# Issuing the output transfers from ScalarE instead of SyncE, and four-image pieces in two of the four blocks of the last stage

## The chip, the cores and the metric

The kernel runs on all 8 cores of one Trainium2 chip. Its time is the device time of the slowest core in microseconds (us). Each core has its own engines: TensorE (PE, matmul), VectorE (DVE), ScalarE (ACT), GpSimd (POOL) and SyncE (SP), which here only issues transfers. The DMA engines, 16 to a core, carry out what any of them issues.

## The reference

The input `x` has 32 images of 128 channels and 56 x 56 pixels, in float32. The layer is a residual block of two quantized convolutions:

```
identity = x
out = _qconv(x, w1)          # 3 x 3, padding 1; input and weights rounded to 8 bits by their largest magnitude
out = relu(_bn(out, gamma1, beta1))
out = _qconv(out, w2)
out = _bn(out, gamma2, beta2)
return relu(out + identity)
```

`_bn` takes the mean and variance of each channel over all images and pixels. So nothing of the final output can be computed before the second convolution is done for all 32 images.

## The kernel before

Every core computes the first convolution for all 128 output channels and all images, and the second for its own 16 output channels. It goes in four stages.

Stage A loads all images and finds their largest magnitude (VectorE). Stage B is the first convolution: ScalarE rounds the pixels, TensorE multiplies, GpSimd and VectorE add the parts, and VectorE takes statistics. 17 of the 32 results are spilled to memory and 15 stay in the ring of image buffers in SBUF. Stage C is the second convolution in 32 steps: VectorE and ScalarE each turn one half of a first result into 8-bit values, TensorE multiplies, VectorE takes the statistics of the result and copies it out of PSUM (the last six stay there). SyncE loads the spilled results again and then the core's own channels of `x`, in four blocks of eight images (`own_loaded`).

Stage D is the stage that the change touches. An image of the output is here 128 partitions x 392 floats (`N2`), 196 KB. A list, `PIECES_D`, cuts the 32 images into pieces `(block, first image, images)`. The first block goes in pieces of 1, 1, 2, 2, 1 and 1 images, the other three in pieces of 2 images, so 18 pieces in all. For every piece, in this order:

- VectorE (line 911) computes x + scale2 * y2 in place over the block of `x` and increments `sum_done`;
- ScalarE (line 638) waits for `sum_done`, computes Relu(. + shift2) in place and increments `relu_done`;
- SyncE (line 379) waits for `relu_done` and issues the transfer to `out`, which adds 16 to `out_stored` when it has landed.

At the end SyncE waits until `out_stored` has the count of all pieces. In the trace this last wait stands at line 132. Nothing else is done in this stage: TensorE and GpSimd are finished. VectorE computes `shift2`, which ScalarE's first piece needs, behind its own first piece (line 815). Each of the three engines works its list of pieces in order; only the semaphores tie them together. The queues of SyncE and of ScalarE both feed the core's 16 DMA engines. ScalarE issues transfers of its own only at the very start of the kernel, the six loads of lines 564 to 569.

Of the kernel before, what the change touches and what calls it, by code (L numbers as in the profile page):

```python
# [17 lines left out]
HW = H * W  # L18
# [33 lines left out]
N2 = (H // BV) * (W // BH)  # L52
TAILS, TAIL = 3, 4
YB = HW // N2
HELD_X = 880
XE = 7
YPARTS = B // YB
# [6 lines left out]
def image_at(p):  # L64

    return (B - SLOTS + p) % B


def slot_b(p):
    return (B - SLOTS + p) % SLOTS  # L70


def place_at(r):

    return (B - SLOTS + r) % B
# [32 lines left out]
Y2_BANKS = 6  # L108

PIECES_D = [(0, 0, 1), (0, 1, 1), (0, 2, 2), (0, 4, 2), (0, 6, 1), (0, 7, 1)]  # L110
PIECES_D += [(k, lo, 2) for k in range(1, YPARTS) for lo in range(0, YB, 2)]


def build_program(nc):
# [13 lines left out]
    out = nc.dram_tensor("out", (P, B * N2), F32, kind="ExternalOutput").ap()  # L128
# [3 lines left out]
    with ExitStack() as ctx:  # L132
# [3 lines left out]
        def sem(name):  # L136
            return ctx.enter_context(nc.semaphore(name))
# [66 lines left out]
        def v(name, count=1):  # L204
            k = names.index(name)
            return numbers[:, k:k + count]
# [13 lines left out]
        out_stored = sem("out_stored")  # L220
# [37 lines left out]
        relu_done = sem("relu_done")  # L258
# [14 lines left out]
        def piece_x(piece):  # L273
            k, lo, n = piece
            if k == 0 and lo == XE - 1:
                return x_last
            if k == 0 and lo < XE:
                return taps_and_x[:, lo * N2:(lo + n) * N2]
            return ring[:, X_SLOT[k], lo * N2:(lo + n) * N2]
# [36 lines left out]
        @block.sync  # L316
        def _(sp):

            for a in range(B):
                j = a % SLOTS  # L320
                if a >= SLOTS:
                    sp.wait_ge(range_found, a - SLOTS + 1)
                elif j == SLOTS - 1:
                    sp.wait_ge(w_ready, 1 + BH)
                if a < B - TAILS:
                    sp.dma_start(ring[:, j, :], x_d[:, a, :]).then_inc(x_loaded[j], 16)
                else:
                    for k in range(TAIL):
                        part = slice(k * HW // TAIL, (k + 1) * HW // TAIL)
                        done = x_loaded[j] if k == TAIL - 1 else tail_loaded[a - B + TAILS][k]  # L330
                        sp.dma_start(ring[:, j, part], x_d[:, a, part]).then_inc(done, 16)

            def next_x(p):
                j = slot_b(p)
                sp.wait_ge(stored[j], (p // SLOTS + 1) * 16)
                sp.wait_ge(aggregated, p + 1)
                sp.dma_start(ring[:, j, :], x_d[:, image_at(p + SLOTS), :]).then_inc(x_loaded[j], 16)

            for p in range(B - SLOTS):
                sp.wait_ge(combined, (p + 1) * CH)  # L340
                sp.dma_start(y1_d[:, p, :], ring[:, slot_b(p), :]).then_inc(stored[slot_b(p)], 16)
                if p > 0:
                    next_x(p - 1)
            next_x(B - SLOTS - 1)
            sp.dma_start(x_held, x_own[:, TAPS * P // 2:(XE - 1) * N2]).then_inc(early_loaded, 16)
            sp.wait_ge(shared_done, B * CH)
            sp.dma_start(ident, diagonal).then_inc(ident_loaded, 16)
            sp.dma_start(same_place, same_channel).then_inc(par_loaded[2], 16)
            sp.dma_start(x_last, x_own[:, (XE - 1) * N2:XE * N2]).then_inc(early_loaded, 16)
            sp.wait_ge(combined, B * CH - 1)  # L350
            sp.dma_start(ring[:, SLOTS, 0:6 * CN2], y1_d[:, place_at(SLOTS), 0:6 * CN2]).then_inc(x_loaded[SLOTS], 16)
            sp.wait_ge(own_done, B * CH)
            sp.dma_start(x_early, x_own[:, 0:TAPS * P // 2]).then_inc(early_loaded, 16)
            sp.wait_ge(combined, B * CH)
            sp.dma_start(ring[:, SLOTS, 6 * CN2:KEPT], y1_d[:, place_at(SLOTS), 6 * CN2:KEPT]).then_inc(x_loaded[SLOTS], 16)
            sp.wait_ge(aggregated, B)
            sp.dma_start(ring[:, SLOTS, KEPT:HW], y1_d[:, place_at(SLOTS), KEPT:HW]).then_inc(x_loaded[SLOTS], 16)

            for r in range(SLOTS + 1, B):
                j = SLOT_C[r]  # L360
                if r == SLOTS + 1:
                    sp.wait_ge(odd_rows_read, AFTER_C[r] + 1)
                    sp.dma_start(ring[:, j, HW // 2:HW], y1_d[:, place_at(r), HW // 2:HW]).then_inc(x_loaded[j], 16)
                    sp.wait_ge(even_rows_read, AFTER_C[r] + 1)
                    sp.dma_start(ring[:, j, 0:HW // 2], y1_d[:, place_at(r), 0:HW // 2]).then_inc(x_loaded[j], 16)
                    continue
                sp.wait_ge(even_rows_read, AFTER_C[r] + 1)
                sp.wait_ge(odd_rows_read, AFTER_C[r] + 1)
                sp.dma_start(ring[:, j, :], y1_d[:, place_at(r), :]).then_inc(x_loaded[j], 16)
            for k in range(YPARTS):  # L370
                sp.wait_ge(even_rows_read, X_AFTER[k] + 1)
                sp.wait_ge(odd_rows_read, X_AFTER[k] + 1)
                lo = XE * N2 if k == 0 else 0
                sp.dma_start(ring[:, X_SLOT[k], lo:HW], x_own[:, k * HW + lo:(k + 1) * HW]).then_inc(own_loaded[k], 16)

            for n, (k, lo, images) in enumerate(PIECES_D):
                sp.wait_ge(relu_done, n + 1)
                at = k * HW + lo * N2
                sp.dma_start(out[:, at:at + images * N2], piece_x(PIECES_D[n])).then_inc(out_stored, 16)
            sp.wait_ge(out_stored, len(PIECES_D) * 16)  # L380


# [180 lines left out]
        def _(act):  # L563
# [71 lines left out]
            for n, piece in enumerate(PIECES_D):  # L635
                act.wait_ge(sum_done, n + 1)
                here = piece_x(piece)
                nc.scalar.activation(here, here, ACT.Relu, bias=v("shift2")).then_inc(relu_done, 1)  # L638


        @block.vector
# [305 lines left out]
```

## Time and profile before

| | us |
|---|---|
| median of three runs | 596.8 (596.0 to 596.84) |
| the profiled execution | 594.81 |
| its span on the slowest core (core 2) | 593.0 |
| spans of the eight cores | 589.3 to 593.0 |
| busy on core 2: VectorE, TensorE matmul, GpSimd, ScalarE | 509.9, 396.9, 286.5, 269.6 |

The span runs from the first to the last instruction on a core; some 1.8 us of the execution lie outside it. Engine busy time is the sum of an engine's instructions, and issuing a transfer isn't counted in it; the issues stand in the rows as SPq and ACTq, the queues of those engines.

### The profile page before, as it was taken

How to read it: one execution, taken by the hardware profiler on the slowest of the kernel's cores; microseconds unless marked ns; L12 is line 12 of the kernel's file. 1: busy time of each engine (PE TensorE's matmuls, PEld its weight loads, DVE VectorE, ACT ScalarE, POOL GpSimd, SP SyncE). 2: the span in 40 equal slices, each digit the busy share in tenths (PEclk: the TensorE clock that was granted, in tenths of full speed). 3: DMA queues.
4: the chain of work that ended last, by engine and by line, in shares of the span. 5: the costliest groups of instructions: out<-in, count | busy, mean ns of one | idle time of the engine just before them, and what ended most of it. 6: DMA issues, size and time to landing. Idle time of an engine off the chain costs nothing.

```text
span 593.0 us, 10756 instructions; the slowest of 8 cores (589.3 to 593.0 us)
## 1 busy us (share of the span) xinstructions
PE 396.9 (67%) x4314; PEld 303.2 (51%) x4314; DVE 509.9 (86%) x836; ACT 269.6 (45%) x254; POOL 286.5 (48%) x268
## 2 busy tenths in 40 slices
PE   0000000000699999999999999999999997887610
PEld 0000000000367877888787778878777675565400
DVE  1189998677989999999999999999999986786484
ACT  0000000000056666575666657566665485676455
POOL 4000000000069999999999999999999500000000
PEclk9999999999999999999999999999999999999965
DMA  8999999999705999999999980000000399999988
GB/s 246 333 341 344 343 340 347 342 339 334 250 15 197 279 312 336 315 349 320 348 322 333 327 281 2 1 2 1 1 2 2 75 317 338 338 341 341 337 323 292
DMA packets 18481, 148.33 MB, mean 250 GB/s; under 512 B 2176, under 2 KB 3712, under 8 KB 8064
## 3 DMA queue, kind: packets, MB, share of 16 engines
q1 hardware_dynamic: 17568, 146.26, 73.8%
q10 hardware_dynamic: 864, 1.39, 0.9%
q8 instruction: 34, 0.56, 0.4%
q14 instruction: 15, 0.12, 0.1%
HBM read 113.92 MB, written 33.72 MB: 249 GB/s over the span
## 4 chain that ended last, share of the span: by engine, by line
DVE 53%; DMA 22%; issue 12%; PE 8%; ACT 3%; SPq 0%; POOL 0%; ACTq 0%; DVEq 0%
DVE ring L786 17%; DVE ring L779 15%; DMA ring<-x 11%; DVE ring L700 9%; DMA ring<-y_spill 7%; PE psum L551 6%; DVE u L755 6%; DMA ring<-gamma_rows 4%; ACT ring L638 2%; DVE by_image L800 1%; PE psum L450 1%; ACT q L629 1%; DVE by_image L779 1%; DVE taps_and_x L911 1%; DVE q L766 0%
## 5 line engine op out<-in xcount | busy, mean ns | idle before, releaser
L409 POOL TENSOR_TENSOR ring<-ring 128x392 f32<-128x392 f32 (+1 forms) x128 | 188.2, 1471 | 24.4 <-ACT ring L607 15.7
L584 ACT ACTIVATE q<-ring,numbers 128x1680 uint16<-128x1680 f32 (+1 forms) x62 | 105.5, 1702 | 119.4 <-DVE numbers L743 119.4
L517 PE MATMUL psum<-q,taps_and_x 128*128 128x196 f16 x1512 | 153.6, 249 | 0.1
L607 ACT COPY ring<-psum 128x588 f32<-128x588 f32 (+1 forms) x128 | 92.7, 724 | 111.3 <-PE psum L505 66.8
L390 POOL TENSOR_TENSOR ring<-q 128x420 f16<-128x420 f16 (+1 forms) x65 | 59.8, 920 | 159.5 <-DVE q L766 159.5
L517 PEld LDWEIGHTS psum<-q,taps_and_x 128*128 128x128 f16 x1512 | 132.9, 96 | 0.3 <-DVE by_image L779 0.3
L786 DVE BATCH_NORM_STATS2 ring<-ring 128x6 f32<-128x392 f32 x252 | 129.2, 551 | 0.1
L779 DVE CUSTOM_DVE_ANT_0 ring<-psum,ring 128x784 f32<-128x784 f32 x128 | 122.4, 956 | 2.0 <-POOL ring L409 1.9
L700 DVE TENSOR_REDUCE ring<-ring 128x1 f32<-128x3136 f32 x29 | 97.8, 3414 | 14.5 <-DMA ring<-x 14.5
L450 PE MATMUL psum<-w_t 128*128 128x384 f16 x92 | 18.9, 349 | 110.2 <-DVE ring L737 109.6
L470 PE MATMUL psum<-u,taps_and_x 128*128 128x392 f16 x256 | 86.2, 337 | 0.2 <-DVE u L755 0.2
L551 PE MATMUL psum<-q,w_t 128*32 128x392 f16 x1536 | 72.5, 342 | 16.5 <-issue 13.1
L470 PE MATMUL psum<-q,taps_and_x 128*128 128x392 f16 x268 | 79.7, 338 | 0.0
L629 ACT ACTIVATE q<-ring,numbers 128x1568 uint16<-128x1568 f32 x32 | 57.9, 1813 | 33.0 <-PE psum L551 23.9
L551 PEld LDWEIGHTS psum<-q,w_t 128*32 128x32 f16 x1536 | 52.7, 96 | 36.3 <-issue 24.1
L450 PEld LDWEIGHTS psum<-w_t 128*128 128x128 f16 x92 | 8.6, 103 | 119.9 <-issue 110.5
L755 DVE TENSOR_TENSOR u<-q 128x812 f16<-128x812 f16 (+1 forms) x65 | 63.7, 980 | 0.1
L881 DVE TENSOR_SCALAR q<-ring,numbers 128x1568 uint16<-128x1568 f32 x32 | 35.1, 1100 | 25.1 <-PE psum L551 17.0
L468 PE MATMUL psum<-q,taps_and_x 128*128 128x392 f16 x134 | 45.3, 338 | 0.0
L468 PE MATMUL psum<-u,taps_and_x 128*128 128x392 f16 x128 | 43.1, 337 | 0.0
L499 PE MATMUL psum<-ring,taps_and_x 128*128 128x196 f16 x256 | 42.2, 246 | 0.0
L499 PEld LDWEIGHTS psum<-ring,taps_and_x 128*128 128x128 f16 x256 | 24.5, 96 | 21.5
(104 smaller groups left out, 284.2 us busy)
## 6 DMA issues: line engine op xcount, KB each, us to landing
ring<-x SPq DMA_DIRECT2D x46, 1568.0 KB, 35.8
y_spill<-ring SPq DMA_DIRECT2D x17, 1568.0 KB, 15.0
ring<-y_spill SPq DMA_DIRECT2D x15, 1568.0 KB, 26.2
ring<-x SPq DMA_DIRECT2D x12, 392.0 KB, 25.7
ring<-x_own SPq DMA_DIRECT2D x3, 1568.0 KB, 41.0
out<-ring SPq DMA_DIRECT2D x12, 392.0 KB, 4.8
ring<-y_spill SPq DMA_DIRECT2D x2, 784.0 KB, 9.0
ring<-w ACTq DMA_DIRECT2D x2, 576.0 KB, 20.8
```

The lines of the kernel that those rows point to most:

```text
L409: nc.gpsimd.tensor_tensor(here[:, 0:2 * rows].rearrange("p (r k) n -> p r k n", k=2), here[:, 2:4].rearrange("p (r k) n -> p r k n", r=1). ...
L468: return pe.matmul(out, weights, crossed, start=start, stop=stop)
L470: return pe.matmul(out, weights, both, start=start, stop=stop)
L499: mm = pe.matmul(shared_psum[:, g % 2, 2], w1_t[:, 5 * k + 1, :], v12[:, half, at + k:at + k + CP, :], start=(k == 0), stop=(k == 1))
L517: mm = pe.matmul(bank, w1_t[:, ODD_ROW * row + 5 * k + weight, :], rows(c, row + 2 * k)[:, :, AT_COL[at_col]:AT_COL[at_col] + W2], start=( ...
L551: mm = pe.matmul(psum[32 * row:32 * row + 32, r % Y2_BANKS, 0:N2], w2_t[:, ky, dx, :, :].rearrange("p k o -> p (k o)"), q[:, r % 2, first: ...
L584: nc.scalar.activation(pixels(p, lo, hi), pixels_in(p, lo, hi), ACT.Identity, bias=v("raised"), scale=v("x_steps")).then_inc(q_ready, 1)
L607: nc.scalar.copy(shared[:, g % 2, 2:2 + parts], shared_psum[:, g % 2, 0:parts]).then_inc(shared_out, 1)
L700: nc.vector.tensor_reduce(x_max[:, a:a + 1], ring[:, a % SLOTS, :], AX.X, ALU.max, apply_absolute_value=True).then_inc(range_found, 1)
L755: nc.vector.tensor_tensor(u[:, h, lo:hi, :], q[:, p % 2, first + 2 * lo:first + 2 * hi - 1:2, :], q[:, p % 2, first + 1 + 2 * lo:first + 2 ...
L779: nc.vector.tensor_tensor_reduce(y1_chunk(g), own_psum[:, g % 2], shared[:, g % 2, 0:4], 1.0, LOWEST, ALU.add, ALU.max, tops[:, g:g + 1]). ...
L786: op = nc.vector.bn_stats(stats[:, p % 2, 2 * c + e, :], y1_chunk(g)[:, 2 * e:2 * e + 2, :])
```

## The change

The loop that issues the output transfers leaves SyncE's program. ScalarE issues each one itself, directly behind the Relu of the piece, after a wait for that Relu's own increment. SyncE keeps the final wait. In `PIECES_D`, block 0 and the last block stay as they are; blocks 1 and 2 go in two pieces of four images each instead of four pieces of two. So there are 14 pieces instead of 18. VectorE's and ScalarE's instructions of those blocks have 1568 elements per partition instead of 784.

```diff
 PIECES_D = [(0, 0, 1), (0, 1, 1), (0, 2, 2), (0, 4, 2), (0, 6, 1), (0, 7, 1)]
-PIECES_D += [(k, lo, 2) for k in range(1, YPARTS) for lo in range(0, YB, 2)]
+PIECES_D += [(k, lo, 4) for k in range(1, YPARTS - 1) for lo in range(0, YB, 4)]
+PIECES_D += [(YPARTS - 1, lo, 2) for lo in range(0, YB, 2)]
@@ SyncE
-            for n, (k, lo, images) in enumerate(PIECES_D):
-                sp.wait_ge(relu_done, n + 1)
-                at = k * HW + lo * N2
-                sp.dma_start(out[:, at:at + images * N2], piece_x(PIECES_D[n])).then_inc(out_stored, 16)
             sp.wait_ge(out_stored, len(PIECES_D) * 16)
@@ ScalarE
                 act.wait_ge(sum_done, n + 1)
                 here = piece_x(piece)
                 nc.scalar.activation(here, here, ACT.Relu, bias=v("shift2")).then_inc(relu_done, 1)
+                k, lo, images = piece
+                at = k * HW + lo * N2
+                act.wait_ge(relu_done, n + 1)
+                act.dma_start(out[:, at:at + images * N2], here).then_inc(out_stored, 16)
```

## Rows read from the trace of the kernel before

**Rows 1.** The chain of waits on core 2, its end: start us, us, what
```profile
574.64 0.02 issue
574.66 11.34 ACT ring L638 x12
```

**Rows 2.** Stage D on core 2 by line and shape: count, busy us, mean ns, idle before
```profile
L638 ACT ACTIVATE ring<-ring,numbers 128x784 f32<-128x784 f32 x12 | 11.3, 948 | 0.0
L638 ACT ACTIVATE taps_and_x<-taps_and_x,numbers 128x392 f32<-128x392 f32 x2 | 1.2, 622 | 1.8 <-DVE numbers L815 1.8
L638 ACT ACTIVATE ring<-ring,numbers 128x392 f32<-128x392 f32 x1 | 0.6, 605 | 0.0
L911 DVE SCALAR_TENSOR_TENSOR ring<-ring,numbers 128x784 f32<-128x784 f32 x9 | 8.6, 1026 | 0.0
L911 DVE SCALAR_TENSOR_TENSOR ring<-ring,numbers 128x392 f32<-128x392 f32 x1 | 0.6, 619 | 0.0
```

**Rows 3.** Core 2, timeline of this stage: start us, us, engine, line
```profile
570.22 1.16 ACT L638 ACTIVATE taps_and_x<-taps_and_x,numbers 128x392 f32<-128x392 f32 x2 [1.76 <-DVE numbers L815]
...
573.07 9.13 DVE L911 SCALAR_TENSOR_TENSOR ring<-ring,numbers 128x392 f32<-128x392 f32 x10
573.50 0.61 ACT L638 ACTIVATE u<-u,numbers 128x392 f32<-128x392 f32 x1
...
574.13 0.33 SPq L379 DMA_DIRECT2D out<-u  x1
```

**Rows 4.** The output transfers' issues on core 2, line 379: ns each, then landing
```profile
L379 SPq DMA_DIRECT2D out<-ring x13: 332/333/875, 574.6 to 586.0; - x13
DMA to landing us min/median/max: 2.4/4.1/6.6
```

**Rows 5.** Waits of SyncE's queue on core 2 at the end
```profile
SPq L379 <- ACT ring L638: 6.6, 12, 0.6
SPq L132 <- DMA out<-ring: 6.2, 1, 6.2
```

**Rows 6.** Core 2 by stretch: us, busy by engine, clock, DMA share, GB/s
```profile
570.00:574.00 4.00, 0.00 (x0) 0.00 (x0) 4.00 (x7) 3.46 (x5) 0.00 (x0) 0.50 0.67 267
574.00:590.00 16.00, 0.00 (x0) 0.00 (x0) 11.02 (x12) 11.96 (x14) 0.00 (x0) 0.50 1.01 364
```

**Rows 7.** Transfers of core 2 from 569 to 593 us: 40 slices, then median landing
```profile
GB/s 376 251 272 230 240 374 193 274 402 395 376 363 361 376 374 371 384 350 392 340 376 345 345 340 355 366 340 335 361 371 392 403 403 397 220 73 37 26 10 0
out<-taps_and_x SPq DMA_DIRECT2D x2, 392.0 KB, 3.2
```

**Rows 8.** Spans of the cores with the two latest ends
```profile
core 2: 593.0 us, clock 0.979
core 4: 592.7 us, clock 0.975
```

**Rows 9.** Core 4, timeline from 571 us: start us, us, engine, line
```profile
571.34 2.51 DVE L911 SCALAR_TENSOR_TENSOR taps_and_x<-ring,numbers,taps_and_x 128x392 f32<-128x392 f32 x3
571.46 1.16 ACT L638 ACTIVATE taps_and_x<-taps_and_x,numbers 128x392 f32<-128x392 f32 x2 [1.76 <-DVE numbers L815]
```

**Rows 10.** Core 4, issues of line 379, their landing, and the last wait
```profile
L379 SPq DMA_DIRECT2D out<-ring x13: 332/333/481, 575.9 to 587.3; - x13
DMA to landing us min/median/max: 2.4/3.8/5.0
...
SPq L132 <- DMA out<-ring: 4.6, 1, 4.6
```

**Rows 11.** ScalarE at the kernel's start, core 2, timeline
```profile
0.75 0.41 ACTq L564 DMA_DIRECT2D ring<-w  x1
1.18 0.45 ACTq L565 DMA_DIRECT2D pars<-par  x1
1.66 0.45 ACTq L566 DMA_DIRECT2D u<-diagonal  x1
2.14 1.27 ACTq L567 DMA_DIRECT2D ring<-gamma_rows  x1
3.44 0.52 ACTq L568 DMA_DIRECT2D ring<-w  x1
4.00 0.56 ACTq L569 DMA_DIRECT2D ring<-w_own  x1
4.59 1.28 ACT L571 ACT_TABLE_LOAD   x1 [4.59 <-issue]
```

**Rows 12.** SyncE issuing on core 2: the first loads (ns), then two later ones
```profile
L326 SPq DMA_DIRECT2D ring<-x x29: 328/3688/11864, 0.7 to 98.8; - x29
...
466.94 0.33 SPq L347 DMA_DIRECT2D u<-diagonal  x1
467.32 0.43 SPq L348 DMA_DIRECT2D u<-same_channel  x1
```

## The prediction

> **What bounds the kernel now.** I read the chain of waits first, from its end. On core 2, the slowest, it ends in twelve Relus of two images, 11.34 us without a gap [rows 1], and behind them lies the last transfer. I then read that stage by line and shape. A Relu of two images takes 948 ns, VectorE's sum of the same piece 1026 ns (the ten pieces from 573.07 us on, one of them of a single image, take 9.13 us [rows 3]: they overlap a little, and VectorE delivers a piece of two every 0.95 us), and ScalarE has no idle time before the `ring` pieces [rows 2]. So the two engines run in step.
>
> Third, the queues. SyncE holds each issue 333 ns, the last begins at 586.0 us, and landings take from 2.4 to 6.6 us [rows 4]. SyncE waits 6.2 us for the last of them [rows 5]: 586.0 + 0.33 + 6.2 = 592.5, and the span ends at 593.0 [rows 8]. Fourth, the stretches: from 574 to 590 us the DMA engines are full (share 1.01) and move 364 GB/s, while from 570 to 574 they stood at 0.67 [rows 6]. So on core 2 the stage is bound by the transfers: a piece of two images (401 KB) needs 401 / 364 = 1.10 us of them and comes every 0.95 us. The queue grows, and the last landing takes 6.6 us, where an early one of the same size took 3.2 [rows 7]. About 3.4 us of core 2's end are backlog.
>
> Fifth, I compared the cores, as the time is that of the latest. Core 4 ends only 0.3 us before core 2 [rows 8], but in another way: it starts its first Relu at 571.46 us [rows 9], 1.2 us later than core 2 (570.22 [rows 3]), issues its last transfer at 587.3, and has at most 5.0 us of landing [rows 10]. It has less backlog and a later start. This matters below.
>
> **The change, part by part.** *SyncE's loop goes.* SyncE had 6.6 us of waiting between issues in the `ring` pieces [rows 5], and was never the late one, so its loop going saves nothing.
>
> *ScalarE's holds come.* After each Relu it now waits for the Relu's own increment, then issues, and only then takes the next Relu. Queued behind the issue on ScalarE is the whole rest of the list, and the DMA engines wait for that. The trace of before has no issue between two Relus, so I bound it. From below: SyncE's issue takes 0.33 us [rows 4], one that follows another at once 0.43 us [rows 12], and between a Relu and SyncE's issue lie 0.02 us (573.50 + 0.61 to 574.13 [rows 3]); with the 0.03 us that lie between ScalarE's issues and its next instruction [rows 11] that is 0.38 us at the least, if the record tells the whole hold. It seems to: ScalarE's last issue at the start begins at 4.00, takes 0.56, and the next instruction on the engine, a table load, starts at 4.59 [rows 11]. So the issue does keep ScalarE's own work waiting. From above: ScalarE's six issues at the start took 0.41, 0.45, 0.45, 1.27, 0.52 and 0.56 us [rows 11], so 0.5 to 0.6 us with the gaps. At that time SyncE was issuing too, which it won't here; but even the first, 0.41, was longer than SyncE's 0.33. The nearest rows are SyncE's in this stage and that 0.41: 0.38 and 0.46 us with gaps. I take 0.42 us. If the recorded issue should not delay the next Relu at all, the hold would be some 0.05 us; that end is the second rival's.
>
> The Trainium skill, "DMA: Bandwidth & Descriptors", section "Issuing engines are not separate DMA queues", says that transfers from any engine end on the same 16 DMA engines, and that the issuing engine only pays a time for starting them which is usually small beside the transfer. By this rule the change of issuer would be worth nothing. In this case 0.42 us stands beside a transfer of 1.10 us and in series with a Relu of 0.95 us; so the rule's "small" does not fit the rows of this stage, and I give it the chance of the second rival.
>
> *The pieces.* A Relu costs 605 ns for 392 elements and 948 for 784 [rows 2]: 0.343 us more for each further image. Four images: 0.948 + 2 x 0.343 = 1.63 us, 0.26 less than two pieces of two. ScalarE's busy time becomes 4 x 0.614 (mean of 622 and 605) + 6 x 0.948 + 4 x 1.63 = 2.46 + 5.69 + 6.52 = 14.67 us (before 2.46 + 14 x 0.948 = 15.73). The pieces also save four holds; 13 lie between the Relus. VectorE needs (1.026 - 0.619) = 0.41 us per further image, so about 1.8 us for a piece of four. ScalarE needs 1.63 + 0.42 = 2.05 us, so VectorE stays ahead; the first piece of four is summed some 2 us before ScalarE comes to it. ScalarE's 0.3 us of idle time behind the second piece is covered by the holds.
>
> *The sum on core 4.* Start 571.46 + 14.67 + 13 x 0.42 (5.46) + 0.02 = 591.6 us for the last issue, against 587.3: 4.3 us later. What is given back is the backlog. With the holds a piece of two images comes every 1.37 us, slower than the DMA engines take it (1.10). A piece of four comes every 2.05 us and needs 2.21, so four of them build 0.6 us of backlog, and the last block drains it by 3 x 0.27 = 0.8 us. The last landing is then the unqueued 3.2 us instead of 5.0. Core 4: 591.6 + 3.2 + 0.4 (587.3 + 5.0 to its end at 592.7) = 595.2 us. For core 2 the same sum starts 1.24 us sooner and gives 594.0, one us over its 593.0: it loses most of its 6.6 us of landing. The cores with early starts and long landings hardly change; the slowest core is now the one that starts this stage last, core 4, and the span grows from 593.0 to 595.2, by 2.2 us.
>
> The profiled execution took 594.81 us, so it becomes 597.0. The runs shown have a median of 596.8, 2.0 us above the profiled one; I carry the difference over to it: **599.0 us**.
>
> The bounds of this case: a hold of 0.35 us gives 13 x 0.07 = 0.9 less, with a landing 0.2 shorter 597.9. A hold of 0.55 gives 1.7 more, and a last landing that is still queued (4.5 us instead of 3.2) 1.3 more: 602.0. The point at which the change costs nothing on core 4 lies at 593.0 = 571.46 + 14.67 + 13 h + 3.6, so h = 0.25 us, which is below every issue in the rows.
>
> **The rivals.**
>
> *Transfers stay the bound* (no change). If the hold is some 0.05 us, ScalarE is done with its last Relu at 571.5 + 0.3 + 14.67 + 0.65 = 587.1 on core 4, as now, the DMA engines stay full at 364 GB/s, and their bytes set the end: 596.8, or up to 598.0 with a hold near 0.35 and a start that is less late. For it: 16 us at share 1.01 [rows 6], and the skill's rule above. Against it: the table load behind the issue [rows 11].
>
> *Faster: larger transfers on full DMA engines.* The place is blocks 1 and 2 and what queues behind them. Rows of 6.3 KB per partition instead of 3.1, and four transfers fewer, could move at the 403 GB/s that the fastest slices of the stage show [rows 7] instead of 364. For the 6.42 MB of the output that is 17.6 - 15.9 = 1.7 us: 595.1. It decides only while pieces come faster than they are moved, so with a hold under 0.15 us (0.95 + 0.15 = 1.10). Against it: the slices of 403 are single ones and the pieces then were all of two images.
>
> *Much slower: ScalarE's issues cost what they cost at the start.* With a hold of 0.6 us and one of 1.27 among them [rows 11], 13 x 0.18 + 0.8 = 3.1 us come on top: 602.1, and up to 604 with two. For it: those are the only issues of this engine in the trace. Against it: SyncE was issuing at the same time and held single issues up to 11.9 us [rows 12], as its queue was full, and in this stage SyncE's longest was 0.875 [rows 4].
>
> **How the numbers follow.** Forecast, 599.0 (597.9 to 602.0): 0.57. Transfers stay the bound (596.2 to 598.0): 0.20. Faster by larger transfers (595.1): 0.11. Much slower (602.0 to 604): 0.12. Something near 0.2%, 1.2 us, is what a measurement of this kernel can tell from no change. The forecast's own range and the much slower case lie above 598.0, less 0.01 of the edge: slower 0.68. The second case gives 0.20 and the edge: same 0.21. Faster 0.11. The range of 8 in 10 takes the first two cases and the lower half of the fourth: 596.2 to 602.5.
>
> **What would show each step.** The hold: in ScalarE's timeline of the stage, gaps of about 0.42 us between Relus with an ACTq issue of 0.33 to 0.41 us in each; gaps under 0.25 would make the forecast wrong. The four-image Relu: 1.63 us. The bound: the DMA share of the stage falls from 1.01 to about 0.85, with idle slices in its first 8 us, and the last wait for landing is about 3 us on every core instead of 4.6 to 6.2. The last issue comes about 20.1 us after the first Relu (15.8 before on core 2). The slowest core is the one with the latest first Relu. If the last landing is still 5 us or more, the backlog was not given back; if the share stays at 1.0 and the landings get shorter while the span falls, the faster rival holds.

## The result: 0.24% slower, as forecast in direction, with the last landing mis-sized

The changed kernel takes 598.05 us (median of ten runs, 596.64 to 598.81) against 596.48 us for the kernel before (ten runs, 596.0 to 597.02). The ratio is 1.0024, with a 95% interval of 1.0016 to 1.0032: 1.4 us slower. The forecast was slower by 2.2 us, 599.0 us; 598.05 lies just above the lower bound of its range, 597.9.

The profiled execution took 597.77 us. Its slowest core is core 6. This is the end of its chain of waits (start us, us, what), which answers to [rows 1]:

```profile
588.79 0.02 issue
588.82 0.34 ACTq L639
589.15 0.05 issue
589.20 0.96 ACT ring L635
590.16 0.02 issue
590.18 0.34 ACTq L639
590.52 0.05 issue
590.57 0.96 ACT ring L635
591.52 0.02 issue
591.54 0.34 ACTq L639
591.88 0.05 issue
591.93 0.95 ACT ring L635
```

Before, the chain ended in one stretch of Relus without a gap. Now there is a hold between each two: 0.02 us from the Relu's end to the issue, 0.34 us of issue, 0.05 us to the next Relu, 0.41 us in all (0.42 by the starts in the timeline). It stands in series with the Relus, in the chain that sets the end.

The same stage by line and shape (count, busy us, mean ns, idle before and who ended it), for [rows 2], and then the issues (ns, min/median/max) with their landing, for [rows 4]:

```profile
L635 ACT ACTIVATE ring<-ring,numbers 128x1568 f32<-128x1568 f32 x4 | 6.4, 1602 | 1.7 <-ACT ring L635 1.2 <-DVE ring L912 0.4
L635 ACT ACTIVATE ring<-ring,numbers 128x784 f32<-128x784 f32 x4 | 3.8, 947 | 1.7 <-ACT ring L635 1.7
L912 DVE SCALAR_TENSOR_TENSOR ring<-ring,numbers 128x1568 f32<-128x1568 f32 x4 | 7.1, 1845 | 0.0
...
L639 ACTq DMA_DIRECT2D out<-ring x9: 338/338/339, 579.4 to 592.9; - x9
DMA to landing us min/median/max: 2.2/2.9/4.2
```

ScalarE had no idle time before its `ring` pieces; now it idles 1.7 us before four of them and again 1.7 before the next four. What ended that idle time is mostly put down to ScalarE's own earlier Relu, because the issue waited for it; the issue itself is in the queue's row (ACTq). VectorE has no idle time, and it stays ahead: the gap of 0.4 us that is put down to it is as long as the others and has its issue in it. The longest landing is 4.2 us, where core 2 had 6.6 and core 4 had 5.0.

The stretches of core 6 (us, busy by engine, clock, DMA share, GB/s), for [rows 6]:

```profile
572.00:576.00 4.00, 0.00 (x0) 0.00 (x0) 3.98 (x7) 2.19 (x3) 0.00 (x0) 0.50 0.55 219
576.00:580.00 4.00, 0.00 (x0) 0.00 (x0) 4.00 (x4) 2.42 (x4) 0.00 (x0) 0.50 0.66 254
580.00:584.00 4.00, 0.00 (x0) 0.00 (x0) 4.00 (x3) 3.17 (x3) 0.00 (x0) 0.50 0.61 243
584.00:588.00 4.00, 0.00 (x0) 0.00 (x0) 3.15 (x4) 3.17 (x3) 0.00 (x0) 0.50 0.96 389
588.00:592.00 4.00, 0.00 (x0) 0.00 (x0) 0.00 (x0) 2.75 (x4) 0.00 (x0) 0.50 1.00 370
```

The DMA engines stand at 0.55 to 0.66 for the first twelve microseconds of the stage. Before, they were full from about its fifth microsecond on. Now they fill only as the four large pieces go out.

Finally, the first Relu of core 6, for [rows 9]:

```profile
572.86 0.62 ACT L635 ACTIVATE taps_and_x<-taps_and_x,numbers 128x392 f32<-128x392 f32 x1 [1.76 <-DVE numbers L816]
```

The span grew from 592.7 us (core 4 of before) to 595.9, by 3.2 us, but 1.4 us of this is the start of the stage: 572.86 against 571.46. All work ahead of the stage is the same in both kernels, and another profiled execution of the changed kernel (`e8_changed_again`, below) has its slowest core start at 570.95, on another chip. So the start of the latest core moves by some 2 us between executions, and two profiled times must not be subtracted. The stage itself, from the first Relu to the end of the span, took 21.24 us on core 4 before and 23.04 on core 6 after: 1.8 us more.

To keep the start out of it, I measured that length on all eight cores of each profile and took the mean. The first part runs from the first Relu to the start of the last issue, the second from there to the end of the span (the last landing and some 0.4 us).

| kernel | to last issue | to the end | stage | ratio to before (95%) |
|---|---|---|---|---|
| before | 15.83 | 6.91 | 22.74 | |
| changed | 20.13 | 3.56 | 23.70 | 1.0024 (1.0016 to 1.0032) |
| e8_changed_again | 20.11 | 3.24 | 23.35 | 1.0021 (1.0010 to 1.0032) |
| e1_issue_only | 23.07 | 3.08 | 26.14 | 1.0064 (1.0051 to 1.0077) |
| e2_pieces_only | 15.87 | 6.65 | 22.52 | 0.9994 (0.9984 to 1.0005) |
| e10_pieces_only_again | 15.86 | 6.21 | 22.07 | 0.9995 (0.9986 to 1.0004) |
| e3_wait_only | 16.16 | 6.03 | 22.18 | 0.9997 (0.9987 to 1.0006) |
| e4_one_behind | 16.02 | 6.64 | 22.66 | 1.0003 (0.9993 to 1.0013) |
| e5_two_issues | 27.97 | 2.58 | 30.54 | 1.0131 (1.0117 to 1.0146) |
| e6_four_holds | 16.89 | 5.25 | 22.14 | 0.9991 (0.9981 to 1.0002) |
| e7_thirteen_pieces | 19.45 | 4.11 | 23.56 | 1.0022 (1.0013 to 1.0031) |
| e9_open_with_two | 15.44 | 6.49 | 21.93 | 0.9989 (0.9980 to 0.9998) |

Each ratio is against the kernel before on the same chip, but the profiles of the experiments come from three chips (e1 to e4; e5 to e8; e9 and e10), and none of them has a profile of the kernel before. The stage column is therefore compared across chips, and the ratio decides.

In the changed kernel the last issue moves 4.3 us later and 3.3 us come back in the last landing. On the mean core the stage is 0.96 us longer; on cores that start late, with little backlog before, more. That is the pattern of the prediction. The means of the same kernel in two profiles differ by 0.35 to 0.45 us, so smaller differences in the stage column say nothing. The parts up to the last issue of the same kernel differ by 0.02 us at most, so that column can be read finely.

### The profile page after: what moved, and what is told of

Its sections match the earlier page's. It is cut to its first block, busy times and chain, and to the rows that moved or that the text cites. A ratio compares the mean times of both kernels' runs of the same rounds, so it can differ in the third digit from the quotient of the medians.

```text
span 595.9 us, 10744 instructions; the slowest of 8 cores (589.4 to 595.9 us)
## 1 busy us (share of the span) xinstructions
PE 399.2 (67%) x4314; PEld 303.4 (51%) x4314; DVE 509.4 (85%) x832; ACT 268.7 (45%) x250; POOL 286.5 (48%) x268
## 4 chain that ended last, share of the span: by engine, by line
DVE 46%; DMA 27%; issue 12%; PE 9%; ACT 3%; ACTq 1%; POOL 0%; DVEq 0%
DVE ring L787 17%; DMA ring<-x 16%; DVE ring L780 15%; DMA ring<-y_spill 7%; PE psum L548 7%; DVE u L756 6%; DMA ring<-gamma_rows 5%; DVE ring L701 3%; PE psum L447 2%; ACT ring L635 2%; DVE by_image L801 1%; ACT q L626 1%; DVE by_image L780 1%; ACTq L639 1%; DVE taps_and_x L912 1%
## 5 line engine op out<-in xcount | busy, mean ns | idle before, releaser
L548 PE MATMUL psum<-q,w_t 128*32 128x392 f16 x1536 | 73.7, 345 | 16.1 <-issue 10.1
```

What stands on the lines that cost most here:

```text
L548: mm = pe.matmul(psum[32 * row:32 * row + 32, r % Y2_BANKS, 0:N2], w2_t[:, ky, dx, :, :].rearrange("p k o -> p (k o)"), q[:, r % 2, first: ...
```

## The experiments

**Which half of the change costs.** The first experiment takes the new issuer and leaves the old pieces:

```diff
-PIECES_D += [(k, lo, 4) for k in range(1, YPARTS - 1) for lo in range(0, YB, 4)]
-PIECES_D += [(YPARTS - 1, lo, 2) for lo in range(0, YB, 2)]
+PIECES_D += [(k, lo, 2) for k in range(1, YPARTS) for lo in range(0, YB, 2)]
```

> ScalarE issues as in the changed kernel, but all 18 pieces of before stay. Theory (the holds on ScalarE set the end): 17 holds of 0.41 us and 15.8 us of Relus, so the last issue comes 22.7 us after the first Relu (20.05 in the changed kernel), and with an unqueued last landing of about 2.5 us the ratio to before is 1.006 to 1.008. Rival A (the pieces of four are what costs): ratio 1.000. Rival B (the issue is free and the DMA engines bound the stage): 1.000 to 1.002, last issue at 16 to 18 us.

Measured: 1.0064 (1.0051 to 1.0077), last issue 23.07 us after the first Relu in the mean: 22.9 to 23.1 on seven cores and 23.7 on core 7, where one early issue took 1.19 us instead of 0.34. The holds are now more in number and ScalarE's two-image pieces come every 1.36 us. Its issues and landings on the slowest core, and its Relus:

```profile
L638 ACTq DMA_DIRECT2D out<-ring x13: 338/338/339, 583.2 to 599.6; - x13
DMA to landing us min/median/max: 2.0/2.6/3.4
...
L634 ACT ACTIVATE ring<-ring,numbers 128x784 f32<-128x784 f32 x12 | 11.4, 948 | 5.0 <-ACT ring L634 3.7 <-DVE ring L911 1.2
```

There are 5.0 us of idle time before twelve Relus, 0.42 each (part of it is put down to VectorE, though each gap holds an issue), and no landing is over 3.4 us: nothing queues any more, and nothing is left to give back. The last landing is 2.64 to 2.73 us on all eight cores, whether their first Relu starts at 570.95 or at 576.66: that is what a transfer of two images takes with nothing queued ahead of it. The larger pieces, then, soften the change; they don't cost. The second experiment takes the other half: SyncE's loop of before with the new `PIECES_D`.

> SyncE issues as before, with the 14 pieces of the changed kernel. Theory: the DMA engines stay full, the last issue comes 15 to 16 us after the first Relu, ratio 1.000 (0.998 to 1.001). Rival A (the pieces of four cost): 1.002. Rival C (larger transfers move faster, 400 GB/s instead of 364): 0.997 to 0.998.

Measured: 0.9994 (0.9984 to 1.0005), and 0.9995 when run again. The last issue comes 15.87 us after the first Relu. The transfers' half alone is no loss, and a gain in time is not shown. But the transfers do move faster. These are two stretches of 4 us of the slowest core (us, busy by engine, clock, DMA share, GB/s): some 8 to 12 us behind the first Relu in the kernel before, and then, in this one, the stretch ahead of it and the same one:

```profile
578.00:582.00 4.00, 0.00 (x0) 0.00 (x0) 4.00 (x5) 4.00 (x5) 0.00 (x0) 0.50 1.03 366
...
579.00:583.00 4.00, 0.00 (x0) 0.00 (x0) 4.00 (x3) 2.98 (x3) 0.00 (x0) 0.50 0.84 320
583.00:587.00 4.00, 0.00 (x0) 0.00 (x0) 4.00 (x4) 3.68 (x4) 0.00 (x0) 0.50 1.04 403
```

With the DMA engines full in both kernels, they move 403 GB/s while the large pieces go out, against 366. All eight cores show it from 8 to 12 us behind their first Relu: 352 to 380 GB/s before, 398 to 414 here; from 16 to 20 us, with the two-image pieces of the last block, it is 333 to 387 here. By an estimate from these rows, the 16 images in large pieces (3.2 MB) need 0.8 us less of the DMA engines so. But just ahead of that the share is 0.84 where it was full before, some 0.7 us of 4 lost: ScalarE waits 0.86 us for VectorE's first sum of four images, and the first large transfer can start only when its Relu of 1.60 us is done. The two about cancel. Whether the longer rows, the smaller number of transfers or the dip just ahead makes the difference, no run separates.

> SyncE issues, 14 pieces, once more, to see whether the 0.9994 of the first run of this kernel is a gain. Theory: the DMA engines are full for most of the stage in either kernel and 6.42 MB at 364 GB/s set its length, so ratio 1.000 (0.999 to 1.0005). Rival C (fewer, larger transfers move faster): 0.9985 or less, and a stage shorter by 0.8 us or more than the 22.7 us of the kernel before in the mean of the cores.

Both ratios lie within the theory's range (0.999 to 1.0005), and rival C's 0.9985 is just at the edge of the intervals (they begin at 0.9984 and 0.9986). The stage of 22.07 us is 0.7 us shorter than the 22.74 of before, but the first run of the same kernel gave 22.52. The large pieces move at 400 to 416 GB/s here too, so the faster rate of rival C is there, but not its gain in time. A gain of 0.05% is possible and none is shown; one of 0.15% is unlikely.

**Wait or issue.** Here SyncE issues, and ScalarE only waits:

```diff
                 nc.scalar.activation(here, here, ACT.Relu, bias=v("shift2")).then_inc(relu_done, 1)
+                act.wait_ge(relu_done, n + 1)
```

> SyncE issues, 14 pieces, and ScalarE only waits for its own Relu after each, without issuing. Theory: of the gap of 0.41 us between Relus the wait is some 0.03 to 0.07 us and the issue 0.34, so ScalarE's last Relu ends under 1 us later than without the wait and the ratio is 1.000 to 1.001. Rival (the drained engine, not the issue, is the hold): gaps of 0.3 us or more stay, last issue 19 to 20 us after the first Relu, ratio 1.002.

Measured: 0.9997 (0.9987 to 1.0006). ScalarE's last Relu ends 16.13 us after the first began, against 15.51 without the wait: 0.62 us for thirteen gaps, 0.05 us each in the mean. That mean hides two cases. Between the large pieces VectorE sets the pace (1.76 us from start to start) with the wait and without, so there the wait costs nothing. In the last block ScalarE sets it. Its four Relus there, in e2_pieces_only and then with the wait:

```profile
L639 ACT ACTIVATE ring<-ring,numbers 128x784 f32<-128x784 f32 x4 | 3.5, 934 | 0.0
...
L639 ACT ACTIVATE ring<-ring,numbers 128x784 f32<-128x784 f32 x4 | 3.8, 948 | 0.1
```

Without a wait four Relus of 0.93 us fill only 3.5 us: each starts 0.09 us before the one ahead of it has ended, every 0.84 us. With the wait they start every 0.98 us, and in the changed kernel every 1.36. So, where ScalarE sets the pace, the wait costs 0.14 us of a hold of 0.52, and the issue 0.38. Both stand in series.

**Is it the place of the issue, or the queue?** The same 14 transfers from ScalarE's queue, each behind the next piece's Relu:

```diff
             for n, piece in enumerate(PIECES_D):
                 ...
-                act.wait_ge(relu_done, n + 1)
-                act.dma_start(out[:, at:at + images * N2], here).then_inc(out_stored, 16)
+                if n > 0:
+                    issue_out(n - 1)
+            issue_out(len(PIECES_D) - 1)
```

Here `issue_out(n)` waits until `relu_done` is n + 1 and issues piece n; its definition is left out.

> ScalarE issues, 14 pieces, but each transfer is issued behind the following Relu instead of behind its own. Theory: the issue then runs while the engine computes, the gaps of 0.41 us vanish, the last issue comes 16 to 17 us after the first Relu, the DMA engines are full again (share near 1.0), ratio 1.000 to 1.002, with every piece issued about a Relu later. Rival (transfers from ScalarE's queue are slower, or the issue holds the computing part too): gaps of 0.35 us or more stay, or the share stays near 0.85, ratio 1.002 to 1.004.

Measured: 1.0003 (0.9993 to 1.0013). First three rows from ScalarE's timeline in the large pieces of core 1, then the `ring` issues of core 6, the slowest, and a stretch of it:

```profile
585.42 1.60 ACT L641 ACTIVATE ring<-ring,numbers 128x1568 f32<-128x1568 f32 x1 [0.16 <-DVE ring L917]
585.42 0.34 ACTq L635 DMA_DIRECT2D out<-ring  x1
587.18 1.60 ACT L641 ACTIVATE ring<-ring,numbers 128x1568 f32<-128x1568 f32 x1 [0.16 <-DVE ring L917]
...
L635 ACTq DMA_DIRECT2D out<-ring x9: 338/459/1159, 580.7 to 591.6; - x9
...
579.00:595.00 16.00, 0.00 (x0) 0.00 (x0) 10.74 (x8) 11.07 (x10) 0.00 (x0) 0.50 0.99 356
```

The issue of 0.34 us begins together with the next Relu, at 585.42, and lies beside it. The gap of 0.16 us between the large pieces is a wait for VectorE, as in e2_pieces_only. The DMA engines are full again (0.99), and the last issue comes after 16.02 us. So transfers from ScalarE's queue are not slower; the order was what cost, an issue that waits for the Relu just before it and so stands between two Relus.

The issues of this kernel are not all short, though. On core 6 they go up to 1.17 us, on core 7 up to 1.46 us, and the last three take 0.8 to 1.2 us on every core. SyncE's last three do the same in e2_pieces_only (0.75 to 1.15 us). Both follow four large transfers that are still queued; in the kernel before, with as long a queue of two-image pieces, the last three took 0.33 to 0.55 us, so a long queue alone doesn't explain it. An issue that lasts longer than the Relu beside it still delays the next Relu: on core 3 one of 1.12 us leaves a gap of 0.68. In all, ScalarE's last Relu ends 15.64 to 15.94 us after the first began, against 15.51 with SyncE issuing: up to 0.4 us, which the backlog hides.

**Twice the issues.** Each piece goes in two transfers of half its columns:

```diff
-                act.dma_start(out[:, at:at + images * N2], here).then_inc(out_stored, 16)
+                mid = images * N2 // 2
+                act.dma_start(out[:, at:at + mid], here[:, 0:mid]).then_inc(out_stored, 16)
+                act.dma_start(out[:, at + mid:at + 2 * mid], here[:, mid:2 * mid]).then_inc(out_stored, 16)
```

> The changed kernel, but ScalarE issues each piece as two transfers of half its columns, one right behind the other: 28 issues, 14 of them added. Theory (time held on ScalarE sets the end): each added issue holds it 0.39 to 0.48 us more, so the last issue comes 5.5 to 6.7 us later, 25.6 to 26.8 us after the first Relu, and the ratio to before is 1.010 to 1.014. Rival B (the DMA engines set the end and the holds matter little): at most 1.004.

Measured: 1.0131 (1.0117 to 1.0146), within what was expected, but the last issue comes 7.8 us later in the mean (7.7 on core 5, the slowest), not 5.5 to 6.7. The second issues on the slowest core:

```profile
L640 ACTq DMA_DIRECT2D out<-ring x9: 338/338/339, 581.2 to 598.8; - x9
L641 ACTq DMA_DIRECT2D out<-ring x9: 338/453/480, 581.6 to 599.2; - x9
L641 ACTq DMA_DIRECT2D out<-taps_and_x x4: 452/452/1260, 572.5 to 578.6; - x4
```

A first issue takes 0.338 us, one right behind another 0.453, and one took 1.26. That is no single case: the second issue of the first piece took 0.90 to 1.26 us on each of the eight cores, and on core 3 three issues took over 1 us. The hold grows from 0.41 to 0.90: 13 x 0.49 = 6.4 us, 0.4 for the second issue of the last pair, and 0.8 for the one long issue make 7.6. The time follows the holds, and the DMA engines, with the same bytes, don't set it (rival B's 1.004 is excluded).

**Four holds only.** ScalarE issues the four pieces of four images, SyncE the rest:

```diff
             for n, (k, lo, images) in enumerate(PIECES_D):
+                if images == 4:
+                    continue
                 sp.wait_ge(relu_done, n + 1)
```

> 14 pieces; ScalarE issues only the four pieces of four images, SyncE the other ten. Theory: a hold costs nothing while pieces still come about as fast as the DMA engines take them (1.60 + 0.41 = 2.01 us against 2.21), and VectorE's pace of 1.77 us hides part of it; the last issue comes about 16.8 us after the first Relu, the stage takes 22.5 us in the mean of the cores as with SyncE alone, ratio 0.999 to 1.001. Rival (each hold comes out at the end wherever it stands): the stage takes 24 us, ratio 1.002 to 1.003.

Measured: 0.9991 (0.9981 to 1.0002), last issue after 16.89 us, stage 22.14 us. These are ScalarE's large pieces and, from its timeline on the slowest core, one hold among them:

```profile
L641 ACT ACTIVATE ring<-ring,numbers 128x1568 f32<-128x1568 f32 x4 | 6.4, 1602 | 2.1 <-DVE ring L919 1.3 <-ACT ring L641 0.8
...
580.31 0.35 ACTq L646 DMA_DIRECT2D out<-ring  x1
580.71 1.60 ACT L641 ACTIVATE ring<-ring,numbers 128x1568 f32<-128x1568 f32 x1 [0.43 <-ACT ring L641]
```

The four holds are there at full size and the last issue is 1.0 us later than in e2_pieces_only, but the second part shrinks by 1.4 us (5.25 against 6.65). So these holds cost nothing in time, and the rival's 24 us is excluded. The reason expected, that pieces come every 2.02 us and the DMA engines need 2.21 for one, is not shown: 2.21 was worked out from the 364 GB/s of the two-image pieces, and at the 397 GB/s that the large ones move at in this kernel (mean of the cores, 8 to 12 us behind the first Relu, share 0.98) one needs 2.02 us. What the numbers do show is that 5.25 us behind the last issue is still well above the 2.6 to 3.1 us of a kernel without a queue, so a last issue that comes 1.0 us later is hidden by the backlog that is left. Whether four holds between two-image pieces would be hidden as well was not tested.

**One hold fewer.** The last block goes in pieces of 2, 4 and 2:

```diff
-PIECES_D += [(YPARTS - 1, lo, 2) for lo in range(0, YB, 2)]
+PIECES_D += [(YPARTS - 1, 0, 2), (YPARTS - 1, 2, 4), (YPARTS - 1, 6, 2)]
```

> The changed kernel with the last block in pieces of 2, 4 and 2 images: 13 pieces. Theory: one hold (0.41 us) and one Relu's fixed part (0.3 us) less, last issue 19.35 us after the first Relu (20.05 in the changed kernel), a last landing at most 0.3 us longer, ratio 1.0010 to 1.0018. Rival (a large transfer near the end queues ahead of the last one and gives it back): last landing 1 us longer or more, ratio 1.002 to 1.003.

> The changed kernel as it is, beside the three others on one chip, as their base: 1.0024 expected (1.0016 to 1.0032), last issue 20.05 us after the first Relu.

Measured: 1.0022 (1.0013 to 1.0031) against 1.0021 for the unchanged base beside it. The last issue comes 0.66 us sooner (19.45 against 20.11), as expected, but the part behind it is 0.87 us longer (4.11 against 3.24). So the gain was not measured (1.0010 to 1.0018 was expected, and the interval reaches into that), and the rival comes nearer: the large transfer second to last queues ahead of the last one and gives back the 0.66 us. The rival had asked for 1 us.

**A version that beats both?** SyncE issues, and the first block opens with one piece of two images:

```diff
-PIECES_D = [(0, 0, 1), (0, 1, 1), (0, 2, 2), (0, 4, 2), (0, 6, 1), (0, 7, 1)]
+PIECES_D = [(0, 0, 2), (0, 2, 2), (0, 4, 2), (0, 6, 1), (0, 7, 1)]
```

> SyncE issues, and the first block opens with a piece of two images in place of two pieces of one: 13 pieces. Theory: VectorE and ScalarE lose two fixed parts (0.14 and 0.28 us), but the first transfer starts 0.4 us + 0.33 us later with two images instead of one, so the DMA engines get their bytes no sooner: ratio 0.999 to 1.001, the stage as long as with 14 pieces. Rival (the first 4 us, in which the DMA engines stand at a share of 0.6 to 0.7, are the loss to be had, and larger first pieces fill them): stage shorter by 0.5 us or more, ratio 0.998 to 0.999.

Measured: 0.9989 (0.9980 to 0.9998), the lowest ratio of all, with an interval that just excludes 1. Against the 14 pieces on the same chip (e10, 0.9995) it is no difference beyond the intervals. The trace doesn't explain it. From VectorE's first sum to the end of the span, its slowest core needs 593.4 - 570.76 = 22.6 us:

```profile
570.76 1.04 DVE L912 SCALAR_TENSOR_TENSOR taps_and_x<-ring,numbers,taps_and_x 128x784 f32<-128x784 f32 x1
```

On core 4 before it was 592.7 - 570.61 = 22.1. In the mean of the cores it is 23.2 us here, 22.9 in e10 and 23.6 before. Its stage column is short against e10's only because the first Relu starts 0.4 us later. So 0.1% may be there, but where it comes from stays open, and it may be chance: of eleven ratios one such interval would not be surprising.

## Why the prediction was right, and where it was not

*The bound before.* Right, in that the transfers and not the issuing set the end: e2, e3, e4 and e6, with SyncE issuing all pieces or ScalarE some or all, move the last issue between 15.87 and 16.89 us, and all their ratios lie between 0.9991 and 1.0003. That the rate of 364 GB/s holds for any size of piece was an assumption, and the large pieces moved faster (398 to 414 GB/s).

*SyncE's loop costs nothing.* Nothing contradicts it; no run tested it alone.

*The hold of 0.42 us.* Measured 0.41 to 0.42, and it does stand in series. The reading of the one place where ScalarE had work behind an issue, the table load at the start [rows 11], was the one that decided. The issues of the start themselves (0.41 to 0.56 us) were higher. For five of the six this fits e5, where an issue right behind another took 0.453 us and a lone one 0.338; the first, 0.41, followed none, and its excess is not explained. On the cores of the changed kernel a single early issue took up to 0.61 us, and 1.19 on one core of e1, which is what was seen of the fourth rival. Long issues are not confined to the start of the kernel: behind the large pieces of e2 and e4, where transfers take 5 to 7 us to land, they take 0.75 to 1.2 us. In the changed kernel, whose queue is short, every issue behind the fourth piece took 0.34 us. That the holds keep their own price low in this way fits the rows and was not tested.

*The Relus.* Four images take 1.602 us, not 1.63, so 14.58 instead of 14.67 us in all. VectorE stays ahead, as predicted (1.845 us, without idle time). The last issue comes 20.05 us after the first Relu on core 6; the sum had 20.15.

*The backlog given back.* Right in kind, mis-sized: this is the term that was off. I took 3.2 us for an unqueued last landing plus 0.4 to the end, 3.6 in all. That is the mean of the cores (3.56), but for another reason, and so luck: on most cores some queue was left. On the slowest core it was 3.0 (core 6), and 2.8 on the slowest core of e8. I had taken the 3.2 from pieces of core 2 that were issued while the last block of `x` was still being loaded (it landed at 574.9) [rows 7]; on core 6 the same pieces were issued after that load and landed in 2.4 and 2.6 us. The eight cores of e1 give the unqueued landing as 2.64 to 2.73 us, on early cores as on late ones. So a late start does not make a landing faster by itself; what differs between the cores of the changed kernel (2.6 to 3.5 us) is what is left of the queue. In e8 the last landing falls from 3.4 us on the core that starts first to 2.4 on the one that starts last; in the first profile the order is less clean. With 3.0 the sum gives 594.6 for core 4 and a growth of 1.6 us, against the 1.4 of the ratio. That it comes so near is in part luck: the sum rests on one execution's starts, and the latest start was 571.5, 572.9 and 571.0 us in the three profiles.

*The DMA share.* I had expected about 0.85; it was (0.55 + 0.66 + 0.61 + 0.96 + 1.00) / 5 = 0.76 on core 6, and the first half is emptier than I thought. I had let the bytes take as long as before, but per unit of share more was moved: 295 GB/s at 0.76 in these 20 us, against 364 at 1.01. This did not change the end, since ScalarE sets it.

*The latest starter is the slowest core.* Right: core 6, with a first Relu at 572.86, ends last, and so does the latest starter of e7 and e8.

*The rivals.* "Transfers stay the bound" needed a hold of some 0.05 us; e4 shows what that would have looked like, 1.0003. The rule of the Trainium skill that stood for it ("DMA: Bandwidth & Descriptors", "Issuing engines are not separate DMA queues") does hold for the transfers: from either queue they keep the DMA engines full (0.99 in e4). But the issue's time was not small here, since it stood between two instructions of the engine that sets the pace. "Larger transfers move faster" was borne out in the rate and not in the time: the large pieces moved at some 408 GB/s on full engines, but of the 1.7 us e2 and e10 leave at most 0.16% of 596, 0.9 us, and show none, as only half of the bytes go in large pieces and the DMA engines run partly empty before the first of them.

## What to carry to other kernels

A compute engine that issues its own output right behind the instruction that made it pays the wait and the whole issue, a gap of 0.41 us here, once per piece. Issued one instruction later, the same transfer runs beside the next instruction, and only an issue that outlasts it delays the engine (up to 0.4 us in all here). What a later last issue loses is returned by a shorter queue as long as there is a queue: 1.0 us of holds was hidden whole in e6, 4.3 us in the changed kernel for the most part (3.3), and the further 7.9 us of e5 came out almost in full (7.2 us in the stage, against e8 on the same chip). So before moving work onto an engine, compare what its holds add up to with the backlog behind the last issue, here 6.9 us against 2.7 + 0.4 without a queue, and do it on the core that starts the stage last.

## What the runs showed of the hardware that I had not expected

An issue right behind another on ScalarE takes 0.453 us instead of 0.338, so splitting a transfer in two more than doubles the hold (0.90 against 0.41 us). And an issue has no fixed price: from ScalarE as from SyncE it took 0.33 to 0.35 us in most cases and 0.75 to 1.2 us behind the large pieces of e2 and e4; single ones went up to 1.46 us (core 7 of e4). What sets it is not shown.

On full DMA engines, pieces of four images moved at 398 to 414 GB/s (e2) and pieces of two at 352 to 380 (before), on every one of the eight cores.

In e4 the issue and the Relu in front of it in program order start at the same moment (585.42), though the issue comes second and the Relu lasts 1.60 us: the engine's queue goes on while its computing part works, as long as no wait for that work stands between them.
